# Scatters of the second token group all issued ahead of the last group's rstd on GpSimd, and a third of the last group's normalisation moved to VectorE

## The chip, the core and the metric

The kernel runs on one NeuronCore of a Trainium2 chip. Its engines are TensorE (PE), VectorE (DVE), ScalarE (ACT), GpSimd (POOL) and SyncE (SP, which here only issues DMAs); each runs its own queue of instructions in order, and they wait for one another by semaphores. The metric is the device time of one execution in microseconds (us).

## What is computed

A small MetaFormer in float32: the input x is (8, 24, 24, 128), so 4608 tokens of 128 channels. Two layers follow, each a token mixer and a feed-forward part, with a normalisation ahead of each. The change lies at the end of the second layer, a switch with 16 experts:

```python
# layer 2, mixer: attention over the 576 tokens of one image, then x = x + gamma * out
# layer 2, feed-forward (xf = normalised tokens, N = 4608):
logits = xf @ switch_w.T + switch_b
probs = softmax(logits, axis=-1)
route_probs = max(probs, axis=-1)
routes = argmax(probs, axis=-1)
pos = (running count of tokens of the same route) - 1
capacity = int(1.2 * N / 16)
buf = zeros((16, capacity, 128)).at[routes, pos].set(xf)
y = einsum('ecd,efd->ecf', buf, expert_w) + expert_b[:, None, :]
gathered = y[routes, minimum(pos, capacity - 1)]
out = where(pos < capacity, gathered, xf) * route_probs
x = x + out
```

## The kernel before

The 4608 tokens lie in R as 36 tiles of 128 tokens (partitions) by 128 channels; nine tiles make a group, so there are four groups, 0 to 3 (`GT = 9`, `NG = 4`; one group is two images). The earlier parts of the kernel (layer 1) are not touched. In the last part the instructions of each engine are written out by a loop over a step n from -3 to 12, with five sub-steps k: attention of image n stands beside the switch of earlier groups. For a group g the steps are fixed by a lag (`behind(n, lag)` is the group whose turn it is at step n):

- n = 2g + 3: VectorE takes the statistics of the nine tiles (`norm_moments`, its last instruction is L149 and raises var6).
- POOL: `rstd6(g)` waits for var6, makes rstd with a power (L155) and nmr = -mean * rstd (L1092), and raises rs6 twice.
- n = 2g + 4: ScalarE normalises the nine tiles, three in each of k = 0, 1, 2 (L1427), after a wait for rs6; each three raise xn6.
- n = 2g + 5: PE transposes the tiles (L1572) and makes the logits (L1580), ScalarE copies between the two (L1391), VectorE adds the bias (L1202).
- n = 2g + 6: VectorE finds the route (`route_max`, `route_first`, `route_slot`, k = 0 to 2, L1210 to L1235); ScalarE takes the exponentials (L1416, at k = 1, raises ex6); PE counts the routes (`counts`, L1590 and L1595, raises cnt6); VectorE places the tokens: `place_counts` at k = 4 (L1242, L1244), then `place_sums` (L1251 to L1256; its L1253 waits for ex6) and `place_index` (L1262 to L1282), whose cast to sidx (L1281) raises sx6.
- POOL: `scatter(g, ts)` issues one indirect DMA a tile (L1081), which writes 128 normalised tokens to their slots in HBM; it waits for sx6. The last group, 3, isn't scattered: `ROUTED = 3` is computed densely, all experts for its tokens, weighted by dense_w and drop_w.

So at n = 10 the normalisation of group 3 and the routing of group 2 stand in the same step. On ScalarE the exponential of group 2 (k = 1) stands behind the first three normalisations of group 3 (k = 0).

Behind the loop, SP waits for all scatters and loads the slots of the 16 experts (xe, L1130), PE transposes and multiplies (L1651, L1639), VectorE adds the experts' bias (L1339), ScalarE stores the results (L1449). POOL gathers rows of groups 0 to 2 (L1107) after all stores. PE multiplies group 3 with all experts (L1671), and VectorE adds all up in R (L1356, L1372, L1345), from where SP stores the output. POOL's order, which the change edits, is written by hand:

```python
rstd6(0)
rstd6(1)
scatter(0, range(GT))
rstd6(2)
scatter(1, range(0, SPLIT))      # SPLIT = 3
rstd6(3)
scatter(1, range(SPLIT, GT))
scatter(2, range(GT))
```

Of the kernel before, what the change touches and what calls it, by code (L numbers as in the profile page):

```python
# [29 lines left out]
ALU = mybir.AluOpType  # L30
# [3 lines left out]
B, S, C = 8, 24, 128  # L34
# [13 lines left out]
GT = 9  # L48
CH = 3 * P
HALF = SS // 2  # L50
NB_SS = -(-SS // P)
# [31 lines left out]
def metaformer_kernel(nc, A, out):  # L83
    ctx = ExitStack()
    with ctx:
# [13 lines left out]
        def late_sem(name):  # L99

            return ctx.enter_context(nc.semaphore(name))
# [861 lines left out]
        PT = pt_tiles  # L963
        PT_AT = [0, P - SS % P]
        hT, lT = wide1, wide2
        SPLIT = 3
        LAST = B + 5
        gidx = sb("gidx", [P, NT], I32)
        prob = sb("prob", [P, NT])
# [14 lines left out]
        var6, rs6, xn6, t_ps, t_hi, t_lo, qk_ps, sh_ok, st_ok, qk_in = (  # L984
            late_sem(n) for n in "var6 rs6 xn6 t_ps t_hi t_lo qk_ps sh_ok st_ok qk_in".split())
        qk_in = [qk_in, late_sem("qk_in1")]
        no_max = late_sem("no_max")
        v_ps, v_ok, e_ps, mx_ok, mT, mH, mL, et_ps, pt_ok, pv, o_ok, k6 = (
            late_sem(n) for n in "v_ps v_ok e_ps mx_ok mT mH mL et_ps pt_ok pv o_ok k6".split())
        l_tr, l_xt, l_ps, lg_ok, d6, ex6, oh6, cnt6, cr6, sx6, rr5, r6 = (  # L990
# [46 lines left out]
        def behind(n, lag):  # L1037


            g = (n - lag) // 2  # L1040
            return g if (n - lag) % 2 == 0 and 0 <= g < NG else None
# [20 lines left out]
        with nc.Block() as block:  # L1062
            @block.gpsimd
            def _(pool):
                for g in range(BEFORE, NG):
                    p = g % 2
                    pool.wait_ge(var5, g + 1)
                    pool.wait_ge(xn5, g - 1)
                    norm_rstd(GT, p, P, rs5)
                    pool.wait_ge(rs5, g + 1)  # L1070
                    pool.wait_ge(t_ps, 3 * (g - 1))
                    for t in range(GT):
                        ins = nc.gpsimd.tensor_scalar(xn[p][:, t, :], R[:, GT * g + t, :], sm[p][:, 4, t:t + 1],
                                                      rstd[p][:, t:t + 1], ALU.subtract, ALU.mult)
                    ins.then_inc(xn5, 1)

                def scatter(g, ts):
                    if ts[0] == 0:
                        pool.wait_ge(sx6, g + 1)
                    for t in ts:  # L1080
                        nc.gpsimd.indirect_dma_start(  # L1081
                            slots, bass.IndirectOffsetOnAxis(sidx[g % 2][:, t:t + 1], 0),
                            xn_buffer(g)[:, t, :], None).then_inc(sc6[g % 2], 16)

                def rstd6(g):
                    p = g % 2
                    pool.wait_ge(var6, g + 1)
                    if g >= 2:
                        pool.wait_ge(xn6, 3 * (g - 1))
                    norm_rstd(GT, p, P, rs6)  # L1090
                    pool.wait_ge(rs6, 2 * g + 1)
                    nc.gpsimd.tensor_tensor(nmr[p][:], sm[p][:, 4, :], rstd[p][:], ALU.mult).then_inc(rs6, 1)  # L1092


                rstd6(0)
                rstd6(1)
                scatter(0, range(GT))
                rstd6(2)
                scatter(1, range(0, SPLIT))
                rstd6(3)  # L1100
                scatter(1, range(SPLIT, GT))
                scatter(2, range(GT))
                pool.wait_ge(pv, NB_SS * B)
                for j in range(NYE):
                    pool.wait_ge(st7[j], 16 * len(range(j, E1, NYE)))
                for t in range(GT * ROUTED):
                    nc.gpsimd.indirect_dma_start(  # L1107
                        fetched[t // GT][:, t % GT, :], None, slots,
                        bass.IndirectOffsetOnAxis(gidx[:, t:t + 1], 0)).then_inc(ga8[t // 3], 16)
# [32 lines left out]
            def _(dve):  # L1142
# [49 lines left out]
                def low_halves(n):  # L1192
                    g, chunks = ahead(n)
                    for c in chunks:
                        dve.wait_ge(t_hi, 3 * g + c + 1)
                        at = slice(g * GN + c * CH, g * GN + (c + 1) * CH)
                        nc.vector.tensor_tensor(lT[:, at], bank[4 + c % 2][:, :CH], hT[:, at].bitcast(F32),
                                                ALU.subtract).then_inc(t_lo, 1)

                def add_bias(g, c):  # L1200
                    dve.wait_ge(l_ps, 3 * g + c + 1)
# [87 lines left out]
                for n in range(-2, LAST):  # L1289

                    stats = n + 2 if n in (0, 1) else behind(n, 3)
                    for k in range(NB_SS):
                        if 0 <= n + 1 < B:
                            maximum(n + 1, k)
                        if k == 0 and n + 2 < B:
                            stack(n + 2)
                        if stats is not None and k < 3:
                            if k == 0 and n not in (0, 1):
                                dve.wait_ge(o_ok, NB_SS * 2 * (stats + 1))
                            if k == 0 and n in (0, 1):  # L1300
                                dve.wait_ge(xn5, stats - 1)
                            elif k == 0 and stats >= 2:
                                dve.wait_ge(xn6, 3 * (stats - 1))
                            elif k == 0:
                                dve.wait_ge(xn5, stats + 3)
                            for t in range(3 * k, 3 * k + 3):
                                ins = nc.vector.bn_stats(st[stats % 2][:, t, :], R[:, GT * stats + t, :])
                        if k == 2 and behind(n, 5) is not None:
                            add_bias(behind(n, 5), 0)
                            add_bias(behind(n, 5), 1)  # L1310
                        if k == 3 and 0 <= n - 1 < B:
                            attended(n - 1, (0, 1, 2))
                        if k < 3 and behind(n, 6) is not None:
                            (route_max, route_first, route_slot)[k](behind(n, 6))
                        if k == 4 and behind(n, 6) is not None:
                            place_counts(behind(n, 6))
                    if stats is not None:
                        norm_moments(d, ins, GT, stats % 2, P, EPS_C if n in (0, 1) else EPS_T,
                                     var5 if n in (0, 1) else var6, mean=0.5 if n in (0, 1) else -0.5)
                    if n == -2:  # L1320
                        low_halves(n)
                        apply5(1)
                    if 0 <= n + 1 < B:
                        low_row(n + 1)
                    if behind(n, 6) is not None:
                        place_sums(behind(n, 6))
                        place_index(behind(n, 6))
                    if behind(n, 5) is not None:
                        add_bias(behind(n, 5), 2)
                    if n > -2:  # L1330
                        low_halves(n)
                    if 0 <= n - 1 < B:
                        attended(n - 1, (3, 4))
# [45 lines left out]
            def _(act):  # L1379
# [13 lines left out]
                for n in range(-3, LAST):  # L1393
                    g = behind(n, 4)
                    for k in range(NB_SS):
# [21 lines left out]
                        if g is not None and k < 3:  # L1417
                            if k == 0:
                                act.wait_ge(rs6, 2 * g + 2)
                                if g == NG - 1:  # L1420
                                    act.wait_ge(pv, NB_SS * (B - 1))
                                elif g >= 2:
                                    act.wait_ge(sc6[g % 2], 16 * GT * (g // 2))
                                else:
                                    act.wait_ge(t_ps, 3 * (g + 3))
                            for t in range(3 * k, 3 * k + 3):
                                ins = nc.scalar.activation(xn_buffer(g)[:, t, :], R[:, GT * g + t, :], ACT.Identity,  # L1427
                                                           bias=nmr[g % 2][:, t:t + 1], scale=rstd[g % 2][:, t:t + 1])
                            ins.then_inc(xn6, 1)
# [37 lines left out]
            def _(pe):  # L1467
# [93 lines left out]
                    last.then_inc(pv, 1)  # L1561

                def router_transposes(g, c):
                    pe.wait_ge(xn6, 3 * g + c + 1)
                    if c == 0:
                        banks_empty()
                    elif c == 2 and l_bank(g, c) is not bank[0]:
                        banks_empty()
                    elif c == 2 and 2 * g + 5 > B + 2:
                        pe.wait_ge(lg_ok, 3 * g)  # L1570
                    for t in range(3):
                        last = nc.tensor.transpose(l_bank(g, c)[:, t * P:(t + 1) * P],  # L1572
                                                   xn_buffer(g)[:, 3 * c + t, :], ident)
                    last.then_inc(l_tr, 1)
                    issued["L"] += 1
# [174 lines left out]
```

## Time and profile before

| | before |
|---|---|
| runs, us | 499.81, 500.08, 506.1 |
| median, us | 500.08 |
| profiled execution, us | 502.13 |
| its span, us | 500.3 |
| mean granted TensorE clock | 0.824 |
| PE busy, share of the span | 76% |
| VectorE busy | 62% |
| ScalarE busy | 31% |
| GpSimd busy | 25% |

The profile is one execution; times in it are microseconds from the start of the span. A line such as L1081 is a line of the kernel before. "Busy" counts the engine's own work, not its waits or the issuing of DMAs by SP and ACT. In the chain of work that ended last, each piece is followed back to what released it; "issue" is time in which an engine waited for nothing that the profile shows. A wait whose end the profile can't put down to an instruction or a DMA is called "remote" in the lists of waits.

### The profile page before, as it was taken

To read this page: it belongs to the slowest core of one execution; us is meant where nothing else is said; L and a number is where in the kernel's file an instruction comes from. 1 tells how busy PE (TensorE), PEld (TensorE's weight loads), DVE (VectorE), ACT (ScalarE), POOL (GpSimd) and SP (SyncE) were. 2 spreads that over 40 slices of the span, in tenths; PEclk is the share of its full clock that TensorE was granted. 3 is DMA by queue.
4 is the path that set the end of the run, shared out by engine and by line. 5 is a ranking of instruction groups with operands and counts; after the bars stand their busy time and mean duration, and the time that the engine had idled before them with its cause. 6 is when DMAs were issued, how large, how long until landed. Compare 5 with 4: busy or idle time off the path is not lost.

```text
span 500.3 us, 6663 instructions
## 1 busy us (share of the span) xinstructions
PE 381.2 (76%) x2125; PEld 325.0 (65%) x2125; DVE 307.9 (62%) x952; ACT 153.8 (31%) x323; POOL 126.0 (25%) x140
## 2 busy tenths in 40 slices
PE   5924849869999999984779999898595188930861
PEld 5924849848878878862679999888594187310320
DVE  5626876775655556794557686746166244841896
ACT  2211154452233333222435557445334033000000
POOL 2831142018000000020016510011707600774000
PEclk9999555568999999997559999979776579985786
DMA  9960100009100000001111111100101185222013
GB/s 183 258 246 1 24 0 1 1 0 401 42 0 1 0 0 0 0 0 26 25 24 31 31 32 30 31 2 7 42 1 42 52 301 205 54 68 68 1 47 94
DMA packets 22907, 29.66 MB, mean 59 GB/s; under 512 B 4121, under 2 KB 18266, under 8 KB 22623
## 3 DMA queue, kind: packets, MB, share of 16 engines
q1 hardware_dynamic: 18366, 22.47, 15.3%
q0 software_dynamic: 1728, 3.54, 2.4%
q10 hardware_dynamic: 2784, 3.29, 1.9%
q8 instruction: 15, 0.25, 0.2%
q14 instruction: 14, 0.11, 0.1%
HBM read 13.48 MB, written 12.78 MB: 52 GB/s over the span
## 4 chain that ended last, share of the span: by engine, by line
PE 18%; DVE 13%; issue 10%; POOL 6%; another core or an unknown queue 2%; ACT 2%; DMA 1%; SPq 1%; DVEq 0%; ACTq 0%; POOLq 0%
DVE R L1356 7%; POOL slots L1081 5%; PE ps L1558 4%; PE ps L1671 2%; PE ps L1639 2%; PE ps L1526 2%; DVE R L1345 1%; PE ps L1651 1%; DVE mx L1158 1%; PE ps L1538 1%; POOL rstd L155 1%; PE ps L1545 1%; DVE K L1173 1%; ACT sH L1408 1%
## 5 line engine op out<-in xcount | busy, mean ns | idle before, releaser
L155 POOL TENSOR_TENSOR rstd<-sm,neg_half 128x9 f32<-128x9 f32 x12 | 21.7, 1809 | 202.9 <-DVE sm L149 202.8
L1558 PE MATMUL ps<-V,wide 128*128 128x129 f32 x400 | 57.8, 298 | 0.0
L1558 PEld LDWEIGHTS ps<-V,wide 128*128 128x128 f32 x400 | 54.8, 214 | 0.0
L797 PE MATMUL ps<-wide,gu_w 128*128 (+1 forms) x108 | 52.2, 483 | 2.5 <-PEq L694 2.5
L828 PE MATMUL ps<-h,wd 128*128 128x384 f32 x120 | 50.2, 500 | 1.6 <-DVE h L913 1.2
L869 ACT ACTIVATE s<-ps 128x384 f32<-128x384 f32 (+1 forms) x60 | 29.4, 490 | 68.2 <-PE ps L801 67.8
L1356 DVE SCALAR_TENSOR_TENSOR R<-ps,dense_w,R 128x128 f32<-128x128 f32 x144 | 38.3, 345 | 18.5 <-PE ps L1671 7.6
L908 DVE TENSOR_TENSOR t<-ps,s 128x384 f32<-128x384 f32 x48 | 26.8, 558 | 30.7 <-ACT s L869 30.4
L1671 PE MATMUL ps<-ew,xTf 128*128 128x512 f32 x48 | 24.1, 648 | 23.7 <-DVE R L1356 19.9
L1158 DVE TENSOR_REDUCE mx<-ps 128x1 f32<-128x576 f32 (+1 forms) x40 | 29.9, 751 | 14.0 <-PE ps L1526 14.0
L801 PE MATMUL ps<-wide,gu_w 128*128 (+1 forms) x108 | 37.2, 345 | 0.3 <-DVE t L908 0.3
L798 PE MATMUL ps<-wide,gu_w 128*128 (+1 forms) x108 | 37.2, 345 | 0.0
L1081 POOL DMA_INDIRECT slots<-xn,sidx x27 | 26.4, 978 | 41.1 <-DVE sidx L1281 33.6
L1402 ACT ACTIVATE wide<-ps 128x576 f32<-128x576 f32 (+1 forms) x40 | 25.9, 647 | 33.7 <-PE ps L1538 33.6
L1671 PEld LDWEIGHTS ps<-ew,xTf 128*128 128x128 f32 x48 | 9.4, 206 | 37.2 <-DVE R L1356 21.6
L913 DVE TENSOR_TENSOR h<-ps,t 128x384 f32<-128x384 f32 x48 | 26.8, 558 | 4.7 <-DVE t L908 3.1
L1526 PE MATMUL ps<-Q,K 97*128 97x288 f32 x80 | 23.2, 382 | 7.0 <-DVE mx L1158 4.0
L797 PEld LDWEIGHTS ps<-wide,gu_w 128*128 128x128 f32 x108 | 21.0, 194 | 9.4 <-issue 3.3
L798 PEld LDWEIGHTS ps<-wide,gu_w 128*128 128x128 f32 x108 | 21.0, 195 | 6.3
L1107 POOL DMA_INDIRECT xn<-slots,gidx x18 | 17.3, 959 | 30.8 <-DMA slots<-wide 25.6
L828 PEld LDWEIGHTS ps<-h,wd 128*128 128x128 f32 x120 | 21.2, 191 | 5.7 <-DVE h L913 4.6
L801 PEld LDWEIGHTS ps<-wide,gu_w 128*128 128x128 f32 x108 | 20.9, 193 | 0.6 <-DVE t L908 0.6
(205 smaller groups left out, 827.4 us busy)
## 6 DMA issues: line engine op xcount, KB each, us to landing
slots<-zrow SPq DMA_DIRECT2D x7, 768.0 KB, 7.7
xe<-slots SPq DMA_DIRECT2D x16, 192.0 KB, 4.0
slots<-wide ACTq DMA_DIRECT2D x16, 192.0 KB, 2.5
xall<-in_x SPq DMA_DIRECT2D x8, 288.0 KB, 6.5
out<-R SPq DMA_DIRECT2D x12, 192.0 KB
Q<-sQK SPq DMA_DIRECT2D x8, 144.0 KB, 2.4
K<-sQK SPq DMA_DIRECT2D x8, 144.0 KB, 2.5
ew<-in_ew SPq DMA_DIRECT2D x1, 1024.0 KB
```

Of the source, the lines that this page charges most:

```text
L797: nc.tensor.matmul(o, gu_w[0][:, w], xTH[:, at], start=True, stop=False)
L798: nc.tensor.matmul(o, gu_w[0][:, w], xTL[:, at], start=False, stop=False)
L801: return nc.tensor.matmul(o, gu_w[1][:, w], xTH[:, at], start=False, stop=True)
L828: nc.tensor.matmul(bank[5 + p][:, :CH], wd[:, k, :], h4[q][:], start=k == 0, stop=k == NB2 - 1).then_inc(dn[q], 1)
L869: nc.scalar.activation(s4[q][:r], bank[q][:r, :CH], ACT.Silu).then_inc(s_ok[q], 1)
L908: d.did(nc.vector.tensor_tensor(t4[q][:], bank[4][:, :CH], s4[q][:], ALU.mult))
L1081: nc.gpsimd.indirect_dma_start(slots, bass.IndirectOffsetOnAxis(sidx[g % 2][:, t:t + 1], 0), xn_buffer(g)[:, t, :], None).then_inc(sc6[g % ...
L1158: nc.vector.tensor_reduce(mx[n % 2][:m, k:k + 1], halves(psum[e_pair(n, k)], m), AX.XY, ALU.max).then_inc(mx_ok, 1)
L1356: nc.vector.scalar_tensor_tensor(at, of, weight, at, ALU.mult, ALU.add).then_inc(s9, 1)
L1526: last = nc.tensor.matmul(psum[e_pair(n, k)][:, h * 512:h * 512 + HALF], K[n % 3][:, i0:i0 + P], Q[n % 3][:, h * HALF:(h + 1) * HALF], sta ...
L1558: last = nc.tensor.matmul(bank[6 + k // 3][:, k % 3 * (C + 1):(k % 3 + 1) * (C + 1)], PT[n % 2][:, jk, i0:i0 + P], V[n % 2][:, jk, :], sta ...
L1671: last = nc.tensor.matmul(bank[3 * (quad % 2) + t], xT3[c][:, t * P:(t + 1) * P], ew[:, 4 * quad:4 * quad + 4, :].rearrange("c e f -> c (e ...
```

## The change

Two things. On POOL, all nine scatters of group 1 stand ahead of rstd6(3), where three did before (SPLIT is gone). And of group 3's nine normalisations, ScalarE leaves out the middle three (k = 1); VectorE does them in a new function, normalise_middle, at k = 3 of step n = 10, between route_slot and place_counts of group 2. It waits for rs6 itself and raises a new semaphore, xn6b, for which PE's transposition of the middle three waits; the counts of xn6 for the last third are lowered to match.

```diff
                 scatter(0, range(GT))
                 rstd6(2)
-                scatter(1, range(0, SPLIT))
+                scatter(1, range(GT))
                 rstd6(3)
-                scatter(1, range(SPLIT, GT))
                 scatter(2, range(GT))
...
+                def normalise_middle(g):
+                    dve.wait_ge(rs6, 2 * g + 2)
+                    dve.wait_ge(pv, NB_SS * (B - 1))
+                    for t in range(3, 6):
+                        ins = nc.vector.tensor_scalar(xn_buffer(g)[:, t, :], R[:, GT * g + t, :], rstd[g % 2][:, t:t + 1],
+                                                      nmr[g % 2][:, t:t + 1], ALU.mult, ALU.add)
+                    ins.then_inc(xn6b, 1)
...
                             (route_max, route_first, route_slot)[k](behind(n, 6))
+                        if k == 3 and behind(n, 4) == ROUTED:
+                            normalise_middle(ROUTED)
                         if k == 4 and behind(n, 6) is not None:
                             place_counts(behind(n, 6))
...
+                            if g == ROUTED and k == 1:
+                                continue
                             for t in range(3 * k, 3 * k + 3):
                                 ins = nc.scalar.activation(xn_buffer(g)[:, t, :], R[:, GT * g + t, :], ACT.Identity,
...
                 def router_transposes(g, c):
-                    pe.wait_ge(xn6, 3 * g + c + 1)
+                    if g == ROUTED and c == 1:
+                        pe.wait_ge(xn6b, 1)
+                    elif g == ROUTED:
+                        pe.wait_ge(xn6, 3 * g + c // 2 + 1)
+                    else:
+                        pe.wait_ge(xn6, 3 * g + c + 1)
```

POOL's queue of instructions from group 2's rstd to its scatters, before. A number behind a tile tells its buffer: xn1 and sidx1 are group 1's, xn0 and sidx0 here group 2's, nmr1 group 3's.

```order
L1092 TENSOR_TENSOR nmr0<-sm,rstd 128x9 [waits rs6]
L1081 DMA slots<-xn1,sidx1 16896x128 [waits sx6]
L1081 DMA slots<-xn1,sidx1 16896x128 x2
L155 TENSOR_TENSOR rstd<-sm,neg_half 128x9 [waits xn6,var6]
L1092 TENSOR_TENSOR nmr1<-sm,rstd 128x9 [waits rs6]
L1081 DMA slots<-xn1,sidx1 16896x128 x6
L1081 DMA slots<-xn0,sidx0 16896x128 [waits sx6]
L1081 DMA slots<-xn0,sidx0 16896x128 x8
```

And the same place in the changed kernel, whose lines are numbered a little differently:

```order
L1091 TENSOR_TENSOR nmr0<-sm,rstd 128x9 [waits rs6]
L1080 DMA slots<-xn1,sidx1 16896x128 [waits sx6]
L1080 DMA slots<-xn1,sidx1 16896x128 x8
L155 TENSOR_TENSOR rstd<-sm,neg_half 128x9 [waits xn6,var6]
L1091 TENSOR_TENSOR nmr1<-sm,rstd 128x9 [waits rs6]
L1080 DMA slots<-xn0,sidx0 16896x128 [waits sx6]
L1080 DMA slots<-xn0,sidx0 16896x128 x8
```

Group 3's rstd and nmr have moved behind six scatters of group 1 and now stand directly ahead of group 2's scatters.

VectorE's queue in step n = 10, before: the end of route_slot of group 2, then place_counts and place_sums, and the end of place_index.

```order
L1235 TENSOR_REDUCE cm0<-w1_0 128x9 [waits r6]
L1242 TENSOR_TENSOR lg0<-ps2,carry 128x144 [waits cr6,cnt6]
L1244 TENSOR_TENSOR carry<-ps2,carry 128x16
L1251 TENSOR_TENSOR w1_0<-lg0,oh0 128x144 [waits r6]
L1253 TENSOR_REDUCE cm0<-lx0 128x9 [waits ex6]
```

The same place in the changed kernel; L1202 is now the new normalisation, and L1248 and L1259 are what L1242 and L1253 were:

```order
L1241 TENSOR_REDUCE cm0<-w1_0 128x9 [waits r6]
L1202 TENSOR_SCALAR wide0<-R,rstd,nmr1 128x128 [waits pv,rs6]
L1202 TENSOR_SCALAR wide0<-R,rstd,nmr1 128x128 x2
L1248 TENSOR_TENSOR lg0<-ps2,carry 128x144 [waits cr6,cnt6]
L1250 TENSOR_TENSOR carry<-ps2,carry 128x16
L1257 TENSOR_TENSOR w1_0<-lg0,oh0 128x144 [waits r6]
L1259 TENSOR_REDUCE cm0<-lx0 128x9 [waits ex6]
```

Three normalisations, the first with a wait for group 3's rs6, now stand ahead of group 2's place_counts.

## Rows read from the trace of the kernel before

**Rows 1.** Chain that ended last, its end: start, us taken, what.
```profile
397.88 2.23 DMA slots<-xn,sidx
400.12 2.43 DMA xe<-slots
402.69 2.15 PE ps L1651 x9
...
493.64 2.10 DVE R L1345 x8
```

**Rows 2.** POOL's timeline, 347 to 399: start, us, instruction, count, idle before.
```profile
347.91 1.23 POOL L1081 DMA_INDIRECT slots<-xn,sidx  x1 [20.94 <-DVE sidx L1281]
...
358.29 0.95 POOL L1081 DMA_INDIRECT slots<-xn,sidx  x1 [0.30 <-issue]
...
361.20 0.21 POOL L1092 TENSOR_TENSOR nmr<-sm,rstd 128x9 f32<-128x9 f32 x1
374.09 1.06 POOL L1081 DMA_INDIRECT slots<-xn,sidx  x1 [12.69 <-DVE sidx L1281]
...
377.83 1.83 POOL L155 TENSOR_TENSOR rstd<-sm,neg_half 128x9 f32<-128x9 f32 x1
379.73 0.21 POOL L1092 TENSOR_TENSOR nmr<-sm,rstd 128x9 f32<-128x9 f32 x1
...
387.78 0.96 POOL L1081 DMA_INDIRECT slots<-xn,sidx  x1 [0.30 <-issue]
...
397.88 0.96 POOL L1081 DMA_INDIRECT slots<-xn,sidx  x1 [0.30 <-issue]
```

**Rows 3.** VectorE's timeline, 371 to 401, placing of groups 1, 2 and 3.
```profile
371.39 0.31 DVE L1242 TENSOR_TENSOR lg<-ps,carry 128x144 f32<-128x144 f32 x1
...
371.96 0.30 DVE L1253 TENSOR_REDUCE cm<-lx 128x9 f32<-128x144 f32 x1
...
373.63 0.17 DVE L1281 CAST sidx<-cm 128x9 int32<-128x9 f32 x1
...
377.54 0.21 DVE L149 TENSOR_SCALAR sm<-sm 128x9 f32<-128x9 f32 x1
...
380.80 0.31 DVE L1242 TENSOR_TENSOR lg<-ps,carry 128x144 f32<-128x144 f32 x1 [0.36 <-PE ps L1595]
...
381.48 0.30 DVE L1253 TENSOR_REDUCE cm<-lx 128x9 f32<-128x144 f32 x1
...
383.16 0.17 DVE L1281 CAST sidx<-cm 128x9 int32<-128x9 f32 x1
...
400.10 0.31 DVE L1242 TENSOR_TENSOR lg<-ps,carry 128x144 f32<-128x144 f32 x1 [8.52 <-remote]
```

**Rows 4.** ScalarE's timeline, 379 to 384.
```profile
379.97 1.26 ACT L1427 ACTIVATE wide<-R,nmr,rstd 128x128 f32<-128x128 f32 x3 [5.07 <-POOL nmr L1092]
381.14 0.30 ACT L1416 ACTIVATE lx<-lx 128x144 f32<-128x144 f32 x1
381.36 2.40 ACT L1427 ACTIVATE wide<-R,nmr,rstd 128x128 f32<-128x128 f32 x6
```

**Rows 5.** Instructions of L161: count, ns min/median/max, first and last start.
```profile
L161 DVE TENSOR_SCALAR xn<-R,sm,rstd x9: 336/342/344, 235.4 to 237.4; 128x128 f32<-128x128 f32 x9
```

**Rows 6.** Waits, 330 to 460: who for whom, us in total, times, longest.
```profile
DVE lg L1242 <- remote: 8.5, 1, 8.5
...
DVE R L1356 <- remote: 6.7, 1, 6.7
```

**Rows 7.** Stretches: length, busy time of each engine (instructions), granted clock, DMA.
```profile
388.00:400.10 12.10, 1.24 (x12) 1.07 (x12) 2.57 (x10) 0.32 (x1) 8.40 (x9) 0.50 0.16 54
402.60:406.50 3.90, 3.81 (x18) 3.78 (x19) 0.34 (x1) 1.47 (x3) 0.00 (x0) 0.50 0.91 294
...
442.00:462.00 20.00, 2.84 (x6) 1.06 (x6) 6.10 (x19) 0.00 (x0) 12.43 (x13) 0.64 0.29 75
```

**Rows 8.** PE's timeline at 391, the counts of group 3.
```profile
391.11 0.80 PE L1595 MATMUL ps<-oh,ones 128*128 128x144 bf16 x9
```

More of the change, by code:

```diff
@@ L965, in metaformer_kernel @@
         hT, lT = wide1, wide2
-        SPLIT = 3
         LAST = B + 5
@@ L986, in metaformer_kernel @@
         qk_in = [qk_in, late_sem("qk_in1")]
-        no_max = late_sem("no_max")
+        no_max, xn6b = late_sem("no_max"), late_sem("xn6b")
         v_ps, v_ok, e_ps, mx_ok, mT, mH, mL, et_ps, pt_ok, pv, o_ok, k6 = (
```

## Prediction

> **What bounds the kernel now.** I read the chain first: only what moves it moves the time. In order of time the chain [rows 1] runs at its end through the last scatter's landing, SP's load of the experts' slots, PE's transpositions and products, and VectorE's additions up to the last instruction. The timeline of POOL [rows 2] shows what stands ahead of that: from 374.09 us nine scatters of group 1 and nine of group 2 follow one another, with one rstd and nmr in between, and the last is issued at 397.88. POOL never waits there for longer than the roughly 0.30 us between two issues. So a microsecond in which POOL stands still there is a microsecond of the kernel. I then read VectorE and ScalarE in the same stretch [rows 3, 4] to see what makes the scatters' indices, and the waits [rows 6] for those that have no plain cause.
>
> The indices of group 2 are ready early today: their chain goes through L1242 at 380.80 and ends with the cast of sidx at 383.16 + 0.17 = 383.33 [rows 3], while POOL first uses them at 387.78 [rows 2]. That is 4.45 us of slack, and it is there because group 3's rstd is squeezed in after only three scatters of group 1.
>
> **Part 1, rstd(3) behind all nine scatters.** Nothing is added: one rstd and one product (1.83 and 0.21 us) go behind six scatters. Group 0 has just the new order, nine scatters and then rstd and nmr: from its first scatter at 347.91 to the end of nmr at 361.20 + 0.21 = 361.41 are 13.50 us [rows 2]. From 374.09 this gives nmr(3) at 387.59; today it ends at 379.73 + 0.21 = 379.94 [rows 2]. All that waits for it comes 7.65 us later. Its own input, the variance, is there at 377.54 + 0.21 = 377.75 [rows 3] and holds up neither order.
>
> Who waits for nmr(3)? On ScalarE the first third of group 3's normalisation, and behind it in the same queue group 2's exponential (L1416), which place_sums(2) needs. On VectorE, from now on, normalise_middle, and behind it place_counts, place_sums and place_index of group 2. So both queues hold group 2's indices back until rstd(3), and rstd(3) stands behind six more scatters. For these indices wait scatter(2) on POOL, then SP's loads, then PE.
>
> **Part 2, a third of the normalisation on VectorE.** The nearest row is VectorE's own normalisation of tiles of the same shape, L161: nine start between 235.4 and 237.4, 0.25 apart, 342 ns each [rows 5]. Three take 0.25 + 0.25 + 0.34 = 0.84 us, from 387.62 (0.03 after nmr, as ScalarE starts today) to 388.46. Their two operations are others than L161's, so I bound the price by ScalarE's, 1.26 for three [rows 4], and by nothing. At nothing no time is won, since ScalarE ends last (below); at 1.26 the chain is 0.3 longer. I take L161, the same engine and shape. ScalarE loses three of the six tiles of 2.40 us, so 1.1 us, which brings group 3's routing that much nearer to nmr(3). But that routing isn't in the chain: today place_counts(3) starts at 400.10 [rows 3], 2.6 ahead of PE's first transposition at 402.69 [rows 1], and the loads come later by as much as the scatters. The relief is hidden behind them and worth 0.
>
> **The sum.** ScalarE: normalise from 387.62, exponential 1.17 later (379.97 to 381.14 today) from 388.79 for 0.30 [rows 4], and VectorE's L1253 0.04 behind it, as today (381.44 to 381.48 [rows 3, 4]): 389.13. VectorE's own way: 388.46, and 0.57 from L1242 to L1253 as in group 1 (371.39 to 371.96 [rows 3]): 389.03. ScalarE ends last by 0.1. From L1253 to the end of the cast is 1.84 in group 1 and 1.85 in group 2 [rows 3]: 390.98. POOL starts 0.29 after a cast that it waits for (373.80 to 374.09): 391.27, against 387.78 today, 3.49 later. Behind another scatter the ninth of a group starts 10.10 after its first (387.78 to 397.88); after a pause, as in group 0, 10.38 (347.91 to 358.29) [rows 2], 0.28 more. Sum: **+3.77 us** at the last scatter, with POOL idle from 387.6 to 391.3. Put shortly: 7.65 later less 4.45 of slack is 3.20, and POOL's start after a wait costs 0.29 and 0.28.
>
> Nothing behind it gives this back: loads, products, additions and the gathers, which wait for the stores of the products, follow one another [rows 1]. One term is open, TensorE's clock. It stands at its low level (granted 0.50, 1.2 GHz) from 388 to 400, where PE works 1.24 us, and still from 402.6 to 406.5, where PE is busy 3.81 of 3.90 us [rows 7]; at the high level (2.4 GHz) that work would take half. The clock can so give back 1.9, or take as much by rising later. PE's work ahead of it stays the same, so I take 0.
>
> The profiled execution took 502.13 us (a span of 500.3 and 1.8 around it); with the sum 505.9. The median of the three runs, 500.08, is 2.05 lower: **503.8**, with 501.8 to 506 as this case's own range, from the clock and the dearer tiles. Two per cent, 10.0 us, is about what a measurement of this kernel can tell from no change, and 3.8 is well inside.
>
> **The rivals.** *A late signal in the new chain (slower).* VectorE's wait ahead of place_counts(3) took 8.5 us, to 400.10, and has no releaser in the profile [rows 3, 6]. What it waits for is PE's count, and that had ended at 391.11 + 0.80 = 391.91 [rows 8]: 8.2 us lie between the finished matmul and the engine that needs it, all while POOL issues scatters [rows 2]. If one signal between 387.6 and 391.3 (the exponential's, or one of place_index's for itself) came as late, the time would be 503.8 + 8.2 = 512.0; from 6.2 us of delay on the kernel is slower by two per cent. Against it: POOL issues nothing in that stretch, and group 1's chain took its 2.4 us with POOL idle too [rows 2, 3]. PE's count of group 2, which does run beside scatters, can come 7.7 late without harm (380.80 to 388.46). The Trainium skill (VectorE: DVE Perf Modes, The TRN2 errata) warns that a high rate of on-completion increments from one engine can deadlock another, and asks to space them. By that rule the chain's own dense increments would be in danger with POOL quiet too; group 1's 2.4 us speak against it, and no run here shows a deadlock.
>
> *The last stretch comes out shorter (faster).* From 442 to 462 VectorE works 6.10 of 20 us, beside 13 gathers [rows 7], and its second wait without a releaser, 6.7 us, lies there [rows 6]. Without that one the time would be 503.8 - 6.7 = 497.1; without all 13.9 idle us 489.9, just over two per cent faster than before. For it speaks only that these waits aren't explained; against it, that gathers and additions shift together.
>
> *The delay doesn't come about.* If group 2's indices passed ahead of rstd(3), scatter(2) would follow scatter(1) with no rstd and nmr between them, 2.1 us earlier than today (377.83 to 379.94 [rows 2]): 500.1 - 2.1 = 498.0. Against it: in both engines' rows of the program the wait for nmr stands ahead of what makes the indices, and neither queue passes a waiting instruction by.
>
> **How the numbers follow.** Likeliest, 501.8 to 506: 0.62. The same with signals some us late beside the scatters or gathers, 506 to 510: 0.12. Rival one, over 510.1: 0.06. Rival two between 490 and 501: 0.12; below 490: 0.03. Rival three, 497 to 501: 0.05. From 499.0 to 508.5 leaves out rival one, the top of the second case, and most of rival two with the edge of rival three, 0.2 in all. Faster by over two per cent 0.03, within 0.91, slower 0.06.
>
> **What would show it.** Right: in POOL's timeline nine scatters from about 374, rstd and nmr done near 387.5, then an idle gap of 3 to 4 us that VectorE's cast of sidx ends; SP's first load near 403.9; from there today's chain, shifted. In VectorE's timeline three short normalisations at the start of that gap, and place_sums waiting a little for ScalarE's exponential. Wrong: scatter(2) before 389 (the indices didn't wait for rstd); a gap over 5 us (a late signal); or a span that differs from SP's shift by more than the clock's 1.9 (the last stretch changed by itself).

## The result and the profile after

| | before | after |
|---|---|---|
| median, us (10 runs each) | 499.94 | 505.16 |
| profiled execution, us | 502.13 | 505.37 |
| its span, us | 500.3 | 503.6 |
| mean granted TensorE clock | 0.824 | 0.888 |
| PE / VectorE busy | 76% / 62% | 75% / 61% |
| ScalarE / GpSimd busy | 31% / 25% | 30% / 25% |

The ratio is 1.0118 with a 95% interval from 1.0078 to 1.0159: the change costs 5.9 us (3.9 to 8.0) of 500, clear of zero and within two per cent. Forecast were 3.8 us. That ratio is of the means of the runs counted as fast, nine of ten after (500.76 to 508.07) but only six of ten before (496.54 to 500.08, while 505.31 to 506.15 count as slow); over all ten runs of each the means, 501.65 and 505.43, differ by 3.8 us.

The mean granted clock is no mark of the change: over the changed kernel's runs it lies between 0.819 and 0.839, or between 0.88 and 0.89, with no clear tie to their time (505.97 us at 0.887, 505.98 at 0.830).

POOL's timeline of the changed kernel, for [rows 2] (start, us, instruction, idle time before it and what ended it):

```profile
372.42 1.05 POOL L1080 DMA_INDIRECT slots<-xn,sidx  x1 [15.34 <-DVE sidx L1287]
...
382.64 0.96 POOL L1080 DMA_INDIRECT slots<-xn,sidx  x1 [0.30 <-issue]
383.62 1.83 POOL L155 TENSOR_TENSOR rstd<-sm,neg_half 128x9 f32<-128x9 f32 x1
385.54 0.21 POOL L1091 TENSOR_TENSOR nmr<-sm,rstd 128x9 f32<-128x9 f32 x1
389.43 1.05 POOL L1080 DMA_INDIRECT slots<-xn,sidx  x1 [3.68 <-DVE sidx L1287]
...
399.64 0.96 POOL L1080 DMA_INDIRECT slots<-xn,sidx  x1 [0.30 <-issue]
```

Nine scatters, rstd, nmr, and then the new hole: POOL idles 3.68 us until VectorE's cast of sidx. From group 1's first scatter to group 2's last are 399.64 - 372.42 = 27.22 us, against 397.88 - 374.09 = 23.79 before [rows 2]: 3.43 more. That interval is the yardstick of most experiments below: in the profiled executions of kernels with one order of scatters it agrees within some 0.1 us, while the total varies by several us.

VectorE's timeline of the same place, for [rows 3]:

```profile
385.78 0.86 DVE L1202 TENSOR_SCALAR wide<-R,rstd,nmr 128x128 f32<-128x128 f32 x3 [7.02 <-POOL nmr L1091]
386.55 0.30 DVE L1248 TENSOR_TENSOR lg<-ps,carry 128x144 f32<-128x144 f32 x1
...
387.29 0.30 DVE L1259 TENSOR_REDUCE cm<-lx 128x9 f32<-128x144 f32 x1
...
388.96 0.17 DVE L1287 CAST sidx<-cm 128x9 int32<-128x9 f32 x1
...
396.60 0.31 DVE L1248 TENSOR_TENSOR lg<-ps,carry 128x144 f32<-128x144 f32 x1 [0.73 <-PE ps L1610]
```

And ScalarE's, for [rows 4]:

```profile
385.78 1.26 ACT L1437 ACTIVATE wide<-R,nmr,rstd 128x128 f32<-128x128 f32 x3 [12.54 <-POOL nmr L1091]
386.95 0.31 ACT L1424 ACTIVATE lx<-lx 128x144 f32<-128x144 f32 x1
```

Both engines stand idle (7.02 and 12.54 us) for group 3's nmr, with group 2's indices behind it. The exponential ends at 387.26, and L1259 starts at 387.29 on it. The last row of VectorE's is place_counts of group 3: at 396.60, 0.4 us after the end of PE's count, where it stood idle for 8.5 us before [rows 6].

Where the 3.3 us between the two spans lie: up to group 1's first scatter the profiled execution of the changed kernel is 1.67 us ahead (374.09 to 372.42, in a stretch that the change doesn't touch); the scatters lose 3.43; from there to the end of the experts' products (the last L1339 ends at 420.98 + 0.56 = 421.54 before, the last L1347 at 423.48 after) it loses 0.18; and the last stretch takes 80.1 instead of 78.8, 1.4 more without rounding. The chain's rows behind the scatters, for [rows 1]:

```profile
402.77 3.59 DMA xe<-slots
...
422.92 0.57 DVE wide L1347
...
496.91 2.10 DVE R L1353 x8
```

Most of the 1.4 us stands in one wait, VectorE's for PE's products with the last experts of group 3's third round, before and after:

```profile
486.42 6.30 DVE L1356 SCALAR_TENSOR_TENSOR R<-ps,dense_w,R 128x128 f32<-128x128 f32 x24 [1.24 <-PE ps L1671]
```

```profile
489.69 6.29 DVE L1364 SCALAR_TENSOR_TENSOR R<-ps,dense_w,R 128x128 f32<-128x128 f32 x24 [2.48 <-PE ps L1686]
```

PE was busy throughout the 3.7 us ahead of 489.69, at a granted clock of 0.50 (1.2 GHz); before, in the 2.4 us ahead of 486.40, it was 0.79 in the mean.

### The profile page after: what moved, and what is told of

Read it like the earlier page. It is cut to its first block, busy times and chain, and to the rows that moved or that the text cites. A ratio compares the mean times of both kernels' runs of the same rounds, so it can differ in the third digit from the quotient of the medians.

```text
span 503.6 us, 6664 instructions
## 1 busy us (share of the span) xinstructions
PE 378.7 (75%) x2125; PEld 321.2 (64%) x2125; DVE 308.8 (61%) x955; ACT 152.0 (30%) x320; POOL 125.7 (25%) x140
## 4 chain that ended last, share of the span: by engine, by line
PE 19%; DVE 13%; issue 13%; POOL 4%; another core or an unknown queue 2%; ACT 2%; DMA 2%; SPq 0%; DVEq 0%; ACTq 0%; POOLq 0%
DVE R L1364 7%; PE ps L1568 4%; POOL slots L1080 3%; PE ps L1686 3%; PE ps L1536 2%; PE ps L1654 2%; DVE R L1353 1%; DVE mx L1156 1%; PE ps L1548 1%; PE ps L1666 1%; PE ps L1555 1%; DVE K L1171 1%; ACT sH L1416 1%; POOL rstd L155 1%
## 5 line engine op out<-in xcount | busy, mean ns | idle before, releaser
L1568 PE MATMUL ps<-V,wide 128*128 128x129 f32 x400 | 54.7, 288 | 0.0
L1568 PEld LDWEIGHTS ps<-V,wide 128*128 128x128 f32 x400 | 51.7, 203 | 0.0
L1686 PE MATMUL ps<-ew,xTf 128*128 128x512 f32 x48 | 25.3, 676 | 22.6 <-DVE R L1364 18.0
```

Source lines behind the costliest of these rows:

```text
L1568: last = nc.tensor.matmul(bank[6 + k // 3][:, k % 3 * (C + 1):(k % 3 + 1) * (C + 1)], PT[n % 2][:, jk, i0:i0 + P], V[n % 2][:, jk, :], sta ...
L1686: last = nc.tensor.matmul(bank[3 * (quad % 2) + t], xT3[c][:, t * P:(t + 1) * P], ew[:, 4 * quad:4 * quad + 4, :].rearrange("c e f -> c (e ...
```

## The experiments

Each kernel was timed in five rounds beside the kernel before on the same chip. The sets of experiments ran on three chips, and that kernel's median went from 498.5 to 502.2 us between them, so ratios are compared, not times.

### POOL's part alone

The kernel before with

```diff
-                scatter(1, range(0, SPLIT))
+                scatter(1, range(GT))
                 rstd6(3)
-                scatter(1, range(SPLIT, GT))
```

> The kernel before with POOL's part alone: nine scatters of group 1, then rstd(3); all nine normalisations of group 3 stay on ScalarE. Theory (both queues hold group 2's indices behind nmr(3), and ScalarE's alone is enough, since its exponential stands behind three normalisations): POOL idles about 3.7 us ahead of group 2's scatters, and from the first scatter of group 1 to the issue of group 2's last are about 27.4 us, as in the changed kernel (27.2), against 23.8 before. The kernel is 3.8 us slower than before, about 503.8. Rival (it is VectorE's new wait ahead of place_counts that holds the indices): no idle time, 23.8 us, about 500.

Ratio 1.0068 (1.0018 to 1.0118), so 3.4 us slower (0.9 to 5.9). POOL's and VectorE's timelines:

```profile
365.70 1.06 POOL L1080 DMA_INDIRECT slots<-xn,sidx  x1 [9.53 <-DVE sidx L1279]
...
382.73 1.06 POOL L1080 DMA_INDIRECT slots<-xn,sidx  x1 [3.69 <-DVE sidx L1279]
...
392.95 0.96 POOL L1080 DMA_INDIRECT slots<-xn,sidx  x1 [0.30 <-issue]
```

```profile
380.58 0.30 DVE L1251 TENSOR_REDUCE cm<-lx 128x9 f32<-128x144 f32 x1 [7.16 <-ACT lx L1414]
```

The same hole, 27.25 us, with no normalisation on VectorE at all: here it is ScalarE's exponential alone that VectorE waits 7.16 us for. The rival, that VectorE's new wait is what holds the indices, falls: they are held without it.

### The third on VectorE alone

The changed kernel with POOL's old order:

```diff
-                scatter(1, range(GT))
+                scatter(1, range(0, 3))
                 rstd6(3)
+                scatter(1, range(3, GT))
```

> The changed kernel with POOL's old order (three scatters, rstd(3), six scatters): only the third on VectorE is left of the change. Theory: nmr(3) is early again, VectorE's three tiles (0.86 us) end about when ScalarE's first three do, the indices are ready some 4 us before POOL needs them. No idle time on POOL, 23.8 us from the first to the last of the 18 scatters, time as before, about 500. Rival (the tiles on VectorE cost what they take, or get in the way of POOL's scatters): 0.9 us or more slower, with scatters further apart than 1.26 us.

Ratio 0.9989 (0.9941 to 1.0037); 23.80 us from first to last scatter (367.84 to 391.64), no hole. VectorE's tiles run beside scatters at 374.09 for 0.89 us (0.86 beside none), and the scatters behind them stand 1.26 apart as ever. This part of the change costs and wins nothing that can be measured.

### rstd behind six scatters

The changed kernel with `range(0, 6)`, rstd6(3), `range(6, GT)`.

> The changed kernel with rstd(3) behind six of group 1's scatters instead of all nine (three before the change). Theory of slack: nmr(3) comes 3 x 1.26 = 3.8 us later than before the change, the indices had 4.45 us of slack, so they are there just in time: POOL idles under 0.3 us, 23.8 to 24.1 us from the first to the last of the 18 scatters, time as before, about 500. Rival (every scatter ahead of rstd costs its share, half of the whole for half of the move): 25.5 us, about 501.9.

Ratio 1.0012 (0.9958 to 1.0065). POOL's and VectorE's rows:

```profile
383.61 0.96 POOL L1080 DMA_INDIRECT slots<-xn,sidx  x1 [0.31 <-issue]
...
393.73 1.05 POOL L1080 DMA_INDIRECT slots<-xn,sidx  x1 [0.30 <-issue]
```

```profile
382.79 0.17 DVE L1288 CAST sidx<-cm 128x9 int32<-128x9 f32 x1
```

The first scatter of group 2 (383.61) follows the one before it after the usual 0.31 us, and its indices were there at 382.96, 0.65 us earlier. From the first scatter (370.00) to the last are 23.73 us. So half of the move is free, as the slack of 4.45 said; the loss isn't a share per scatter.

### Indices freed from both queues

POOL's order stays that of the change; group 2's exponential goes ahead of group 3's normalisation on ScalarE, and normalise_middle behind place_index on VectorE:

```diff
-                        if k == 1 and behind(n, 6) is not None:
+                        if k == (0 if behind(n, 4) == ROUTED else 1) and behind(n, 6) is not None:
                             p = behind(n, 6) % 2
                             act.wait_ge(d6, behind(n, 6) + 1)
...
-                        if k == 3 and behind(n, 4) == ROUTED:
-                            normalise_middle(ROUTED)
...
                         place_index(behind(n, 6))
+                    if behind(n, 4) == ROUTED:
+                        normalise_middle(ROUTED)
```

> The changed kernel, but group 2's indices no longer stand behind nmr(3): ScalarE takes group 2's exponential ahead of group 3's normalisation, and VectorE does its third after place_index(2). POOL's order stays that of the change. Theory (the loss is the indices' wait in the two queues and nothing else): scatter(2) follows nmr(3) at once, idle time 0.2 us, 23.8 us from the first to the last scatter, time as before, about 500; group 3's routing comes some 6 us later than before and is hidden behind the loads. Rival (rstd behind a burst of nine scatters is itself what costs, or group 3's later routing): still 3 us or more slower than before.

Ratio 0.9986 (0.9944 to 1.0029). POOL's rows:

```profile
384.95 0.21 POOL L1091 TENSOR_TENSOR nmr<-sm,rstd 128x9 f32<-128x9 f32 x1
385.32 1.06 POOL L1080 DMA_INDIRECT slots<-xn,sidx  x1 [0.17 <-issue]
...
395.68 0.96 POOL L1080 DMA_INDIRECT slots<-xn,sidx  x1 [0.30 <-issue]
```

rstd stands behind nine scatters, and group 2's follow it after 0.17 us; 23.87 us (371.81 to 395.68). VectorE's cast had ended at 381.14 + 0.17. So the loss of the change is the wait of group 2's indices in the two queues: without it none is left that can be measured.

### Only the exponential freed

The first half of the last diff alone; VectorE's wait for nmr stays.

> The changed kernel, with group 2's exponential ahead of group 3's normalisation on ScalarE; VectorE's third stays ahead of place_counts(2). Theory (either queue alone holds the indices, VectorE's to within 0.1 us of ScalarE's): POOL idles 3.6 us ahead of group 2's scatters, 27.2 us from the first to the last of the 18 scatters (23.8 before), about 3.6 us slower than before. Rival (ScalarE's exponential alone holds them): no idle time, 23.8 us, time as before.

Ratio 1.0067 (1.0023 to 1.0111), so 3.4 us slower. POOL's timeline:

```profile
371.05 1.06 POOL L1080 DMA_INDIRECT slots<-xn,sidx  x1 [11.45 <-DVE sidx L1287]
...
387.92 1.06 POOL L1080 DMA_INDIRECT slots<-xn,sidx  x1 [3.51 <-DVE sidx L1287]
...
398.24 0.96 POOL L1080 DMA_INDIRECT slots<-xn,sidx  x1 [0.30 <-issue]
```

A hole of 3.51 us (27.19 in all), 0.17 less than with both: VectorE's queue alone holds the indices nearly as long as ScalarE's alone did above.

### rstd taken off POOL

The kernel before with POOL's scatters unbroken; the exponential ahead of the normalisation, as above, and

```diff
-                rstd6(3)
...
+                                    act.wait_ge(var6, ROUTED + 1)
+                                    nc.scalar.activation(sm[g % 2][:, 3, :], sm[g % 2][:, 5, :], ACT.Sqrt).then_inc(sd7, 1)
+                                    act.wait_ge(rs7, 2)
...
+                        dve.wait_ge(sd7, 1)
+                        nc.vector.reciprocal(rstd[p], sm[p][:, 3, :]).then_inc(rs7, 1)
+                        dve.wait_ge(rs7, 1)
+                        nc.vector.tensor_tensor(nmr[p][:], sm[p][:, 4, :], rstd[p], ALU.mult).then_inc(rs7, 1)
```

> The kernel before (all normalisations on ScalarE), with group 3's rstd taken off POOL: ScalarE takes a square root, VectorE the reciprocal and nmr, behind group 2's indices and exponential. POOL issues 18 scatters with nothing between them. Theory (POOL's unbroken work from the first to the last scatter is the chain): 21.6 us from the first to the last scatter instead of 23.8, and the kernel 2.2 us faster than before (0.4%); group 3's routing, some 2 to 3 us later and with two more table loads on ScalarE, stays hidden behind the loads. Rival (the two table loads or group 3's later routing come into the chain): PE's first transposition waits for place_counts(3), and the gain is gone or turned round.

Ratio 1.0048 (1.0014 to 1.0082), slower. The scatters did become shorter, 21.63 us (377.98 to 399.61). But in the profiled execution VectorE's timeline, and PE's below it, show another wait in the chain:

```profile
387.79 0.17 DVE L1330 TENSOR_TENSOR nmr<-sm,rstd 128x9 f32<-128x9 f32 x1
403.67 0.44 DVE L1199 TENSOR_TENSOR lg<-ps,rb 128x48 f32<-128x48 f32 x3 [15.71 <-remote]
```

```profile
394.98 1.47 PE L1588 MATMUL ps<-rt,xT 128*128 128x16 f32 x6
406.18 0.28 PE L1598 MATMUL ps<-oh,tri 128*128 128x144 bf16 x1 [9.74 <-DVE oh L1222]
...
407.88 2.15 PE L1659 MATMUL ps<-konst,xe 128*128 128x128 f32 x9 [0.82 <-DVE carry L1241]
```

PE has the last logits at 396.45, VectorE goes on at 403.67, after the scatters. Group 3's counts come late, and PE begins the experts 8.27 us after the last scatter's issue instead of 4.81 (397.88 to 402.69 before [rows 1]); the 2.2 won are given back. This profiled execution took 510.25 us against a median of 503.67, so its 15.7 us aren't the usual size. That the gain doesn't come is in the ratio; that this wait takes it in the other executions too is not shown.

### No gathers

The changed kernel without its 27 gathers and without the waits for them.

> The changed kernel without POOL's 27 gathers (left out: the rows of groups 0 to 2 aren't fetched, VectorE adds what the buffers hold). Theory (signals come late while POOL issues indirect DMAs; that is the idle time of VectorE between about 441 and 464 us): VectorE's second of the three rounds of group 3, 32.4 us in the changed kernel, takes about 19, as its third, and no wait without a releaser is left in this stretch; 13 to 16 us faster than the changed kernel, so about 10 faster than before. Rival (VectorE's idle time there has another cause, the additions' own waits): the second round stays near 32 us, the time within 3 us of the changed kernel.

Ratio to the kernel before 0.9722 (0.9655 to 0.9788), 14 us faster than it, so by the two ratios some 20 faster than the changed kernel; forecast were 13 to 16. (The kernel leaves out fetching the rows of groups 0 to 2; VectorE adds what the buffers hold.) VectorE's second round of group 3, in the changed kernel and then without gathers:

```profile
445.37 1.92 DVE L1353 SCALAR_TENSOR_TENSOR R<-xn,prob,R 128x128 f32<-128x128 f32 x7
447.61 0.35 DVE L1353 SCALAR_TENSOR_TENSOR R<-xn,prob,R 128x128 f32<-128x128 f32 x1 [0.32 <-issue]
449.00 0.35 DVE L1353 SCALAR_TENSOR_TENSOR R<-xn,prob,R 128x128 f32<-128x128 f32 x1 [1.03 <-issue]
...
453.20 0.35 DVE L1364 SCALAR_TENSOR_TENSOR R<-wide,drop_w,R 128x128 f32<-128x128 f32 x1 [1.05 <-issue]
459.60 0.35 DVE L1364 SCALAR_TENSOR_TENSOR R<-ps,dense_w,R 128x128 f32<-128x128 f32 x1 [6.05 <-DMA slots<-zrow]
...
477.77 2.45 DVE L1353 SCALAR_TENSOR_TENSOR R<-xn,prob,R 128x128 f32<-128x128 f32 x9
```

```profile
443.52 2.45 DVE L1349 SCALAR_TENSOR_TENSOR R<-xn,prob,R 128x128 f32<-128x128 f32 x9
...
462.31 2.45 DVE L1349 SCALAR_TENSOR_TENSOR R<-xn,prob,R 128x128 f32<-128x128 f32 x9
```

32.4 us become 18.8 for the same 61 instructions. (The named releaser, a DMA of layer 1, had ended long before; what ended that wait isn't known.) So the idle time comes with the gathers. But the theory of late signals doesn't cover all of it. Among the nine additions L1353 of a round the program has a wait only ahead of each third, so the additions at 447.61 and 449.00 wait for nothing, and yet VectorE idles 0.32 and 1.03 us ahead of them. Whether the idle time comes with the number of gathers or with their being unbroken, the next two tell.

### Gathers in batches

The kernel before with a pause ahead of the second and third nine gathers, until VectorE has done a third and two thirds of its additions for group 3 (s9 counts them):

```diff
                 for t in range(GT * ROUTED):
+                    if t % 9 == 0 and t:
+                        pool.wait_ge(s9, 51 * (t // 9))
                     nc.gpsimd.indirect_dma_start(
```

> The kernel before, with POOL's 27 gathers in three batches of nine: the second and third wait until VectorE's additions of the first and second third of group 3 are done (s9 of 51 and 102), about when their rows are next needed but one. Theory (signals come late after some 10 us of unbroken indirect DMAs, and on time after a pause): VectorE's second round, 32 us before, takes 20 to 24; the kernel is 8 to 12 us faster than before, about 0.98. Rival (the lateness goes by the number of gathers, wherever they stand): the same idle time, spread over the second and third round, time as before.

Ratio 0.9651 (0.9603 to 0.9699): 17.5 us faster than the kernel before, more than the 8 to 12 expected; the medians are 483.57 and 501.92. VectorE's and POOL's timelines:

```profile
442.11 2.45 DVE L1347 SCALAR_TENSOR_TENSOR R<-xn,prob,R 128x128 f32<-128x128 f32 x9
...
460.89 2.45 DVE L1347 SCALAR_TENSOR_TENSOR R<-xn,prob,R 128x128 f32<-128x128 f32 x9
```

```profile
426.47 1.00 POOL L1109 DMA_INDIRECT xn<-slots,gidx  x1 [27.81 <-DMA slots<-wide]
...
441.80 0.95 POOL L1109 DMA_INDIRECT xn<-slots,gidx  x1 [4.32 <-DVE R L1358]
...
460.59 0.95 POOL L1109 DMA_INDIRECT wide<-slots,gidx  x1 [6.93 <-DVE R L1358]
```

All 27 gathers are there, with pauses of 4.32 and 6.93 us, and the second round takes 18.8 us as with none, where the kernel before takes 33.1 (442.60 to 475.74). It isn't their number that costs.

The same with threes, the second and third three of a round let go 15 and 30 additions into it:

> The kernel before, with the gathers in threes, each let go by VectorE's additions (s9 of 15 and 30, then 51, 66, 81, 102, 117, 132). Theory of unbroken issue: three gathers take 3.8 us and 15 additions 3.9 us or more, so there is hardly a pause within a round but one between rounds; as good as the batches of nine, 8 to 12 us faster than before, or better where late additions themselves hold the next gathers back. Rival (number of gathers): time as before.

0.9614 (0.9544 to 0.9684), the same as the batches of nine within the intervals. Beside it the changed kernel with the batches of nine:

> The changed kernel with the same three batches of nine gathers. Theory: the loss ahead of SP's loads (27.2 us instead of 23.8 from the first to the last of the 18 scatters) is untouched by what the last stretch does, so it is 3.4 us slower than the kernel before with batches. Rival (part of the measured loss of the change, 5.9 us, comes from the last stretch): 2 us or less slower than the kernel before with batches.

0.9726 (0.9679 to 0.9774). Against the kernel before with batches that is 0.0075 of 501.9, 3.8 us, between the two point values (no direct comparison was made, and the two intervals, each about 2.4 us to either side, leave its size loose). POOL's rows give 27.23 us from first to last scatter with the change and 23.81 without (373.89 to 397.70):

```profile
375.57 1.06 POOL L1080 DMA_INDIRECT slots<-xn,sidx  x1 [13.44 <-DVE sidx L1289]
...
392.58 1.05 POOL L1080 DMA_INDIRECT slots<-xn,sidx  x1 [3.68 <-DVE sidx L1289]
...
402.80 0.95 POOL L1080 DMA_INDIRECT slots<-xn,sidx  x1 [0.30 <-issue]
```

So the loss at the scatters is the same whatever the last stretch does. The kernel before with its gathers in batches is faster than both kernels of this case.

## Why the prediction came out

- **Part 1, nmr(3) later.** Forecast 13.50 us from group 1's first scatter to the end of nmr; it was 385.75 - 372.42 = 13.33, so nmr(3) came 7.5 us later than before and not 7.65. The slack of 4.45 us was shown by the kernel with six scatters ahead, which loses nothing.
- **Who waits.** Both queues hold the indices, each nearly as long as the other: the hole is 3.69 us with ScalarE's alone, 3.51 with VectorE's alone, 3.68 with both, 0.17 with neither. "ScalarE ends last by 0.1" was 0.17.
- **Part 2, worth 0.** The third alone gave 0.9989 (0.9941 to 1.0037). The three tiles took 0.86 us (0.84 forecast). That group 3's routing comes 1.1 us nearer to nmr(3) was mis-sized: the last bias ends 393.26 - 385.75 = 7.5 us behind nmr against 388.97 - 379.94 = 9.0 before, 1.5 nearer, still outside the chain.
- **The sum.** +3.77 at the last scatter; measured 3.43. Half of the difference is nmr, the other half the term for the pause: the nine scatters after it took 10.21 us from first to ninth issue, not 10.38. Both have one source: the terms were taken from group 0, whose first scatter took 1.23 us, while the first ones here took 1.05. The part between, from nmr to group 2's first scatter, was forecast at 3.68 and took 3.68.
- **Nothing gives it back, and the clock.** From the last scatter to the experts' end it moved by 0.18 us: PE's first transposition starts 4.84 us behind the last scatter's issue (4.81 before), and the clock rises at about 408.0 (406.5 before), so there 0 for the clock was right. But "from there today's chain, shifted" missed the last stretch by 1.4 us in the profiled execution, 1.24 of it the wait for PE at the lower clock shown above. The kernels with rstd behind six scatters and with the indices freed have the same 2.48 us there and lose nothing at the scatters, so this is not the change's doing.
- **The size in the runs.** 5.9 us (3.9 to 8.0) against 3.8: the forecast of the difference lies just below the interval, while the forecast time, 503.8 in a range of 501.8 to 506, holds the measured 505.16. The kernels with the same hole give 3.4 (0.9 to 5.9) and 3.4 (1.2 to 5.6), the pair with batches 3.8, and the means of all ten runs 3.8. The runs don't show a second loss. That the other 2 us are spread of the runs is likely and not shown.
- **The rivals.** The first, a late signal, didn't come into the new chain, where POOL is quiet. On the contrary, place_counts(3), 8.5 us late before, was on time after the hole. The second rival priced the last stretch right (13.9 idle us) without a cause; the runs without gathers and with batches tied it to unbroken gathers. The third, scatter(2) free of rstd, needed other queues: with them the loss went, and the gain of 2.1 needs rstd off POOL, where it didn't come (in the one profiled execution a late start of VectorE took it back).

## What to carry to other kernels

When work is moved in one engine's queue, follow its result through the other queues to what stands *behind* its waiters there: here a normalisation that was nobody's bottleneck stood ahead of the indices that the moving engine itself needed next. Slack is a length, not a yes or no: a move behind three more scatters (3.7 us) fitted into 4.45 us of it, one behind six more (7.5 us) did not. And a wait without a releaser that recurs beside one kind of work is worth an experiment of its own: here it led to 17.5 us, three times what the change costs.

## What the runs showed of the hardware

VectorE goes on late while POOL issues many indirect DMAs without a pause. In the kernel before, PE's count was done at 391.91, ten scatters into a run of fifteen, and VectorE went on at 400.10, 8.2 us later. The twelve traces agree. In the six with a run of twelve or more scatters there, VectorE went on 1.7 to 8.2 us after PE's result; in the six where only nine follow the pause for rstd(3) or the hole, within 0.4 us. Two of the rows, with twelve (rstd behind six scatters; the count was done at 390.04) and with nine (indices freed; done at 395.54):

```profile
391.75 0.31 DVE L1249 TENSOR_TENSOR lg<-ps,carry 128x144 f32<-128x144 f32 x1 [2.06 <-remote]
```

```profile
395.57 0.31 DVE L1248 TENSOR_TENSOR lg<-ps,carry 128x144 f32<-128x144 f32 x1 [0.38 <-issue]
```

With the gathers it is the same: 27 in three batches with pauses of 4.32 and 6.93 us left VectorE's round at 18.8 us where unbroken ones made 33.1, and the whole kernel is 3.5% faster. It isn't the number of DMAs, since batches do as well as none.

What is late isn't known. Not every signal is: in the same run of fifteen scatters, ScalarE took VectorE's result after 0.03 us (389.65 to 389.68) and PE after 0.15 (390.89 to 391.04). And beside the gathers VectorE idles ahead of additions that wait for nothing, so a late signal can't be the whole of it. What holds VectorE up, and how long a pause is needed, wasn't tested; the threes, with pauses of 0.4 to 2.6 us, did as well as the nines.

The Trainium skill (VectorE: DVE Perf Modes, The TRN2 errata) warns that a high rate of semaphore increments from one engine can deadlock another. VectorE's own dense chain in the hole, ten increments in 1.8 us, ran as in group 1, and no run showed a deadlock; what the runs show is delay, and it goes with POOL's DMAs.
